# Relative scores of a decoder block as 32-row products inside the projection stage

**Trace summary.** How to read it: one execution, slowest core, us unless ns; L and a number is a source line. 1 busy time by engine, 2 the same in 40 slices (tenths; PEclk the granted TensorE clock), 3 DMA queues, 4 the chain that set the end, 5 groups by cost and what they waited for, 6 DMA issues and landing times. The chain is left out here.

```text
span 1851.5 us, 31111 instructions
## 1 busy us (share of the span) xinstructions
PE 1636.5 (88%) x10440; PEld 1474.5 (80%) x10440; DVE 1158.9 (63%) x1910; ACT 794.5 (43%) x2079; POOL 564.0 (30%) x394
## 2 busy tenths in 40 slices
PE   3999999999857887788778787789999999999998
PEld 3989988999846666666666666589999999999997
DVE  7887885211168988888888988754554444445432
ACT  3334332111167777777777867344222222223211
POOL 3000001000057777777777777422000000000000
PEclk9999998555569999999999999889999999999999
DMA  4545534543388887887787876433101110120010
GB/s 134 139 125 158 154 104 133 169 143 143 120 208 242 233 233 231 240 236 233 230 252 224 248 224 213 129 100 95 50 14 45 29 27 27 28 54 23 14 36 27
DMA packets 182991, 253.24 MB, mean 137 GB/s; under 512 B 79154, under 2 KB 107954, under 8 KB 182526
## 3 DMA queue, kind: packets, MB, share of 16 engines
q1 hardware_dynamic: 182910, 252.17, 46.6%
HBM read 185.77 MB, written 64.72 MB: 135 GB/s over the span
## 5 line engine op out<-in xcount | busy, mean ns | idle before, releaser
L1620 DVE TENSOR_TENSOR arena<-arena,p_pg 128x400 f32<-128x400 f32 x128 | 73.0, 570 | 318.9 <-ACT arena L1520 316.1
L1520 ACT ACTIVATE arena<-p_ph,p_b_col 128x400 f32<-128x400 f32 x128 | 76.0, 594 | 389.4 <-PE p_ph L55 389.2
L1003 POOL TENSOR_TENSOR p_sc<-p_sc,p_rsum 100x400 f32<-100x400 f32 x128 | 150.4, 1203 | 236.0 <-DVE p_rsum L1155 236.0
L1047 ACT ACTIVATE p_sc<-p_sc,p_nmax 100x100 f32<-100x100 f32 x512 | 185.9, 365 | 54.8 <-DVE p_nmax L1105 54.8
L799 PE MATMUL p_pr<-p_rel,p_q_bd 128*128 128x100 f32 x800 | 187.8, 440 | 3.3 <-PEq L326 3.3
L799 PEld LDWEIGHTS p_pr<-p_rel,p_q_bd 128*128 128x128 f32 x800 | 187.6, 331 | 3.8 <-issue 3.8
L53 PE MATMUL p_pout<-p_hg_hi,p_w_lo 128*128 128x400 f32 x512 | 183.2, 358 | 1.0 <-DVE p_hg_lo L1626 0.9
L53 PE MATMUL p_ph<-p_xnt_hi,p_w_lo 128*128 128x400 f32 x512 | 178.8, 349 | 0.0
L54 PE MATMUL p_ph<-p_xnt_lo,p_w_hi 128*128 128x400 f32 x512 | 178.0, 348 | 0.0
L55 PE MATMUL p_ph<-p_xnt_hi,p_w_hi 128*128 128x400 f32 x512 | 177.9, 348 | 0.0
L55 PE MATMUL p_pout<-p_hg_hi,p_w_hi 128*128 128x400 f32 x512 | 176.4, 344 | 0.0
(11 more groups left out here) (232 smaller groups left out, 4284.7 us busy)
## 6 DMA issues: line engine op xcount, KB each, us to landing
p_ct_raw<-in_ctx_t SPq DMA_DIRECT2D x32, 1444.0 KB, 6.4
p_cn_raw<-in_ctx_n SPq DMA_DIRECT2D x32, 1280.0 KB
rel_scratch<-p_rs SPq DMA_DIRECT2D x40, 500.0 KB, 2.6
p_rel<-rel_scratch SPq DMA_DIRECT2D x32, 600.0 KB
p_w_raw<-in_w SPq DMA_DIRECT2D x32, 256.0 KB, 2.7
q_scratch<-p_q SPq DMA_DIRECT2D x8, 800.0 KB, 3.7
k_scratch<-p_k SPq DMA_DIRECT2D x8, 800.0 KB, 6.1
mem_scratch<-arena SPq DMA_DIRECT2D x8, 800.0 KB, 3.8
```

Source lines behind the costliest of these rows:

```text
L1003: nc.gpsimd.tensor_tensor(sc[:, h, :], sc[:, h, :], rsum[:, h].unsqueeze(2).to_broadcast([T, HP, T]), ALU.mult).then_inc(prob_ok, 1)
L1047: last = nc.scalar.activation(sc[:, h, :], sc[:, h, :], ACT.Exp, bias=nmax[:, h:h + 1], scale=SCALE, accum_out=sums[:, h:h + 1])
L1520: nc.scalar.activation(h[:, f % 2, :], p_h[f % 2][:, 0:GT], ACT.Gelu, bias=b1_col[:, f:f + 1]).then_inc(gelu_ok, 1)
L1620: nc.vector.tensor_tensor(h[:, f % 2, :], h[:, f % 2, :], p_g[:, 0:GT], ALU.mult).then_inc(mul_ok, 1)
```

**Timings so far.**

| what | value |
|---|---|
| time, median of three | 1855.58 us |
| profiled execution's own time | 1853.28 us |
| its span | 1851.5 us |
| mean granted clock of TensorE | 0.917 |
| PE busy | 1636.5 us (88%) |
| DVE busy | 1158.9 us (63%) |
| ACT busy | 794.5 us (43%) |
| POOL busy | 564.0 us (30%) |
| HBM read, written | 185.77 MB, 64.72 MB |

**Reference program.**

```python
q, k, v = proj(Wq, bq), proj(Wk, bk), proj(Wv, bv)        # (b, 16, 100, 32)
dist = jnp.arange(s)[:, None] - jnp.arange(s)[None, :]
dist = jnp.clip(dist, -MAX_REL, MAX_REL) + MAX_REL
rel_pos = rel_emb[dist]                                    # (100, 100, 32)
scores = jnp.einsum('bhqd,bhkd->bhqk', q, k)
scores = scores + jnp.einsum('bhqd,qkd->bhqk', q, rel_pos)
scores = scores / np.sqrt(HEAD_DIM).astype(np.float32)
```

**Modification.**

`phase_relate` and its DRAM copy of q by heads are taken out. The projection stage of each group now makes, for each of its 4 sequences, q (32 rows, 100 query positions as the stationary operand) times all 199 vectors, for each of 16 heads, in 2 rounds of 8 products. The four products of a head set use four different strips of 32 rows and four PSUM banks (`p_r`); one set of four banks serves all rounds. ScalarE copies the even rounds out of PSUM (100 partitions x 1592 elements), VectorE the odd ones, into one of two places of `rs`, which is stored as whole rows of 16 x 199 values. The window of 100 is cut when the mix stage loads the row, by a row pitch of RP - 1 in the read. The other PSUM tiles of the stage share a ring of four banks. The loads of the first sequence of the mix stage, and of the output weights, go out in the projection stage. Stage buffers share memory with later ones.

```diff
-REL_STORES = 10
-REL_PLACES = 4
+WR = 2 * T - 1
+RP = NH * WR + 16
+ROUNDS = 2 * GB
...
-        rel_d = dram("rel_scratch", (HG, P, T * T))
+        rel_d = dram("rel_scratch", (B, T * RP))
...
-            phase_relate(nc, sem, x, rel, q_bd0, q_h, q_d, k_d, v_d, mem_d, rel_d, first)
...
+def relative(row, p):
+
+    return row[T - 1:T - 1 + T * (RP - 1)].rearrange("(q r) -> q r", q=T)[p, 0:NH * WR].rearrange(
+        "q (h w) -> q h w", w=WR)[:, :, 0:T]
...
-        p_t = ps("p1_pt", [P, 2, 512])
-        p_mm = ps("p1_pmm", [P, 3, 512])
-        p_den = ps("p1_pden", [P, 512])
-        p_num = ps("p1_pnum", [P, 512])
+        p_r = ps("p1_pr", [P, 4, 512])
+        ring = ps("p1_ring", [P, 4, 512])
...
+        mm_order = ("h0", "h1", "h2", "h3", "h4", "d0", "n0", "h5", "h6", "d1", "n1", "h7", "v0", "d2", "n2", "t0", "t1",
+                    "v1", "v2", "d3", "n3", "t2", "t3", "v3")
+        bank = {name: ring[:, i % 4] for i, name in enumerate(mm_order)}
...
+                def store_r(g, b):
+                    sp.wait_ge(ra_ok, GB * g + b + 1)
+                    sp.wait_ge(rv_ok, GB * g + b + 1)
...
+                    for p in parts(T):
+                        sp.dma_start(to[p, 0:NH * WR], rs[p, b % 2].rearrange("q h w -> q (h w)")).then_inc(st_r[b % 2], DMA)
...
-                    for o in range(1, HG):
-                        sp.dma_start(q_h[o][:, toks].rearrange("p (b t) -> p b t", t=T), q_sb[:, :, o, :]).then_inc(st_q, DMA)
...
-                        sp.dma_start(q_bd0[r, h, rows(g), :], q_sb[r, :, 0, :]).then_inc(st_bd, DMA)
...
+                def relative_out(g, n):
+                    if n % 2:
+                        return
+                    b = n // 2
+                    act.wait_ge(r_ok, ROUNDS * g + n + 1)
+                    if not (first(g) and b < 2):
+                        act.wait_ge(st_r[b % 2], 2 * DMA * (2 * g + b // 2))
+                    nc.scalar.activation(rs[:, b % 2, 0:NH // 2, :].rearrange(
+                        "q (o j) w -> q j o w", j=HP), p_r[0:T, :, 0:2 * WR].rearrange("q j (o w) -> q j o w", o=2),
+                        ACT.Copy).then_inc(ra_ok, 1)
...
+                def relative_out(g, b):
+                    dve.wait_ge(r_ok, ROUNDS * g + 2 * b + 2)
+                    if not (first(g) and b < 2):
+                        dve.wait_ge(st_r[b % 2], 2 * DMA * (2 * g + b // 2))
+                    nc.vector.tensor_copy(rs[:, b % 2, NH // 2:NH, :].rearrange("q (o j) w -> q j o w", j=HP),
+                                          p_r[0:T, :, 0:2 * WR].rearrange("q j (o w) -> q j o w", o=2)).then_inc(rv_ok, 1)
...
                     memory(g, 0)
+                    relative_out(g, 0)
                     if more:
                         normalize(g + 1)
                     memory(g, 1)
+                    relative_out(g, 1)
                     value(g, 0)
                     memory(g, 2)
                     if more:
                         norm_lo(g + 1, 1 - par, range(2))
                     value(g, 1)
+                    relative_out(g, 2)
                     value(g, 2)
                     memory(g, 3)
                     if more:
                         norm_lo(g + 1, 1 - par, range(2, DC))
                     value(g, 3)
+                    relative_out(g, 3)
...
+                def relative_rows(g, n):
+
+                    b, half = n // 2, n % 2
+                    if first(g) and n == 0:
+                        pe.wait_ge(ld_rel, HP * DMA)
+                    pe.wait_ge(q_ok, HG * (g + 1))
+                    if n or not first(g):
+                        pe.wait_ge((rv_ok, ra_ok)[n % 2], GB * g + (n + 1) // 2)
+                    for o in range(2):
+                        for j in range(HP):
+                            r = slice(j * HD, (j + 1) * HD)
+                            last = nc.tensor.matmul(p_r[0:T, j, o * WR:(o + 1) * WR], q_sb[r, b, 2 * half + o, :], rel[r, :],
+                                                    start=True, stop=True)
+                    last.then_inc(r_ok, 1)
...
-                    memory(g, 0)
+                    memory(g, 0, more)
+                    relative_rows(g, 0)
                     head(g, par, HG + 1)
+                    relative_rows(g, 1)
                     head(g, par, HG + 2)
-                    memory(g, 1)
+                    memory(g, 1, more)
+                    relative_rows(g, 2)
                     head(g, par, HG + 3)
-                    value(g, par, 0)
-                    memory(g, 2)
+                    relative_rows(g, 3)
+                    value(g, par, 0, more)
+                    memory(g, 2, more)
+                    relative_rows(g, 4)
                     if more:
                         norm_t(g + 1, range(2))
-                    value(g, par, 1)
-                    value(g, par, 2)
-                    memory(g, 3)
+                    value(g, par, 1, more)
+                    relative_rows(g, 5)
+                    value(g, par, 2, more)
+                    memory(g, 3, more)
+                    relative_rows(g, 6)
                     if more:
                         norm_t(g + 1, range(2, DC))
-                    value(g, par, 3)
+                    value(g, par, 3, more)
+                    relative_rows(g, 7)
...
-                        sp.dma_start(rel[p], heads.rearrange("h (q k) -> q h k", q=T)[p]).then_inc(ld_rel, DMA)
+                        sp.dma_start(rel[p], relative(from_row, p)).then_inc(ld_rel, DMA)
```

More of the change, by code:

```diff
@@ L118, in decoder_block @@
                  "vt": first["vt"][0:T], "xin": first["xin"][0:T], "kt": first["kt"].rearrange("p (g t) -> p g t", t=T)}
[L120 to L125, removed]
-            phase_relate(nc, sem, x, rel, q_bd0, q_h, q_d, k_d, v_d, mem_d, rel_d, first)
         norm = ExpertNorm(nc, sem, outer, x2_d, ident, npow, eps)
         w_raw = outer.enter_context(nc.sbuf_tensor("p4_w_raw", [P, 2, DC * EF // 2], F32))
+        ahead = outer.enter_context(ExitStack())
+        wo_raw = ahead.enter_context(nc.sbuf_tensor("p3_wo_raw", [P, HG, D], F32))
+        bo_row = ahead.enter_context(nc.sbuf_tensor("p3_bo_row", [T, D], F32))
+        ct_raw = ahead.enter_context(nc.sbuf_tensor("p3_ct_raw", [P, DC, C], F32))
+        rel0 = norm.xt[:].rearrange("t b d -> t (b d)")[:, 0:NH * T].rearrange("q (h k) -> q h k", h=NH)
+        first.update(rel=rel0, ct_raw=ct_raw[:], wo_raw=wo_raw[:], bo_row=bo_row[:])
+        phase_project(nc, sem, x, ctx_t, wq_t, bq, wk_t, bk, wv_t, bv, wo_t, bo, mem, z, alpha, rel_rev, ident, gate, npow,
+                      eps, arena, norm, first, rel_d, q_d, k_d, v_d, mem_d)
         def experts_load(sp):
@@ L137, in experts_load @@
                              w1[0].rearrange("(c p) f -> p c f", p=P)[:, cs, :]).then_inc(sem(f"p4_ld_w{n}"), DMA)
-        phase_mix(nc, sem, x, ctx_n, ctx_t, wo_t, bo, ident, gate, npow, eps, first, norm, experts_load, q_d, k_d, v_d,
+        phase_mix(nc, sem, x, ctx_n, ctx_t, ident, gate, npow, eps, first, norm, experts_load, q_d, k_d, v_d,
                   mem_d, rel_d, x2_d)
+        ahead.close()
         phase_experts(nc, sem, w1, b1, w2, b2, w_raw, ident, npow, norm, arena, x2_d, out)
@@ L157, in __init__ @@
         self.rstd, self.ss = sb("rstd", [T, GB]), sb("ss", [T, GB])
-        self.xnt_hi = [sb(f"xnt_hi{n}", [P, DC, GT], F32R) for n in range(2)]
-        self.xnt_lo = [sb(f"xnt_lo{n}", [P, DC, GT], F32R) for n in range(2)]
+        self.xnt1 = sb("xnt1", [P, 2, DC, GT], F32R)
+        self.xnt_hi = [sb("xnt_hi0", [P, DC, GT], F32R), self.xnt1[:, 0]]
+        self.xnt_lo = [sb("xnt_lo0", [P, DC, GT], F32R), self.xnt1[:, 1]]
         self.cn2 = sb("cn2", [E, 1])
@@ L264, in ps @@
             return ctx.enter_context(nc.psum_tensor(name, shape, F32))
-        w_raw = sb("p1_w_raw", [P, 2, DC, D])
         w_hi = sb("p1_w_hi", [P, 3, DC, D], F32R)
         w_lo = sb("p1_w_lo", [P, 3, DC, D], F32R)
+        w_raw = sb("p1_w_raw", [P, 2, DC, D])
+        rel = sb("p1_rel", [P, WR])
+        rs = sb("p1_rs", [T, 2, NH, WR])
         bqk = sb("p1_bqk", [P, 2, HG])
@@ L277, in phase_project @@
         spot = sb("p1_spot", [T, 1])
-        xn = sb("p1_xn", [T, GB, D])
-        xnt_hi = [sb(f"p1_xnt_hi{n}", [P, DC, GT], F32R) for n in range(2)]
-        xnt_lo = [sb(f"p1_xnt_lo{n}", [P, DC, GT], F32R) for n in range(2)]
+        xn = arena[0:T, 0:GB * D].rearrange("t (b d) -> t b d", b=GB)
+        xnt_hi, xnt_lo = norm.xnt_hi[::-1], norm.xnt_lo[::-1]
         q_sb = sb("p1_q", [P, GB, HG, T])
@@ L286, in phase_project @@
         sg_hi, sg_lo = sb("p1_sg_hi", [P, HG, GT], F32R), sb("p1_sg_lo", [P, HG, GT], F32R)
-        mo = arena[:, 0:HG * GT].rearrange("p (b g t) -> p b g t", b=GB, g=HG)
-        sg = [arena[:, (HG + n) * GT:(HG + n + 1) * GT] for n in (0, 1)] + [sb("p1_sg2", [P, GT])[:]]
-        den = arena[:, (HG + 2) * GT:(HG + 4) * GT].rearrange("p (n t) -> p n t", n=2)
```

(147 more changed lines are left out.)

132 lines of the change are left out of this document (23 added, 109 removed).

**After the run.** The kernel now needs 7.4% less time.

The changed kernel takes 1718.46 us (median of four, 1717.84 to 1722.03) against 1857.01 us for the kernel before (median of four, 1855.28 to 1858.82). The ratio is 0.9258 with a 95% interval of 0.9241 to 0.9275: about 138 us less. The prediction was 1702 us, with 1678 to 1732. The profiled execution took 1717.84 us at a span of 1715.9 us, so it can be compared mark by mark with the 1851.5 us of before.

The account below looks back on a forecast made before the run. TensorE was taken to bound both touched stages: 1855.6 us, less 192 for the relative stage, plus 32 for rounds, plus 12 for waits, less 6 at the mix stage start, gives about 1702 us, range 1678 to 1732.

Parts of the forecast that it names:

- about 192 us: Relative stage, taken to lie wholly on the path: removing it and the 2 us after it saves about 192 us.
- 0.5 us for a round of 8 products: Projection stage, TensorE: two sets of four and a fill make 0.5 us a round, 32 us for 64 rounds.
- The price of one set of four: Projection stage, TensorE: four products on four row strips, 199 columns, taken as 0.18 us from the mix stage's scores.
- the fixed price of a round: Projection stage, TensorE: a fill of 0.15 us in each round, beside its two sets of four.
- 12 us for TensorE waiting on the one set of banks: Projection stage: TensorE at times waits for a copy out of PSUM, 1.5 us a group, 12 us in all.
- 6 us for the earlier load of the relative scores: Mix stage start: the first sum waits 9.50 us for relative scores; loading them earlier saves 6 us.
- The rival that had the strips not overlap at all: Projection stage: no strip overlap, rounds wait for copy and store, 3 us or more each; about 1860 us; slower given 0.03.
- the 154 us that the prediction took off: Whole kernel: the forecast's net saving, from 1855.6 us before to about 1702 us.

**Why the prediction was right, with several of its terms mis-sized.**

**What the change removed.** The prediction took away about 192 us: the whole relative stage, in which TensorE's products ran for 187 us at half the clock. That was right. In the profiled executions the stretch from VectorE's last sum of v in the projection stage to the first score product of the mix stage fell from 192.4 to 5.1 us, 187.3 us less. The 5 us left are the last copy and the start of the next stage, which the estimate left out. This is the main cause of the measured 138 us: 187 us of stage are gone, and 65 us of added time in the projection stage come back. A run of the kernel before with a fifth of those products took 1758.16 us instead of 1856.18: TensorE set the stage, and with its work cut the DMA engines, at a share of 1.02, held most of the 85 us that it still took. The change does away with that second bound as well, since the stores now go out beside the products of the projection stage, where the DMA share was 0.51 and is now 0.66, although the kernel writes 80.1 MB instead of 64.7.

**Why the same scores cost TensorE less in the new place.** The prediction did not take this apart. The old stage had 800 instructions of 100 columns. The new rounds have 1024 of 199 columns, but they start in fours, 0.17 us from one four to the next, so the time goes by 256 times 199 columns: 0.64 of the old number. And they run at full clock. In the expert stage of the kernel before, the same kind of product of 400 columns follows its neighbour after 0.34 us at half the clock (1203.59 and 1203.93 us) and after 0.18 us at full clock (1216.95 and 1217.13 us). If the products of the old stage scaled alike, which is an estimate from these rows, they would have taken about 100 us at full clock, so that some 85 of the 187 us were the price of the clock. No run raised the clock in the old stage, so how much a cure for the clock alone would have gained is not shown.

**What a round costs on TensorE.** The prediction said 0.5 us for a round of 8 products, 32 us for 64 rounds. This is the term that failed: a round costs 1.04 us, 67 us in all, read from a group's period of 34.35 us before and 42.71 us after. The price of one set of four, four instructions on the four strips of 32 rows, was right (0.18 us predicted; 0.174 us by a run with half of the products, whose period was 39.92 us). The count was wrong. Each fp32 product is two instructions, so a round has 16 instructions and four sets, not two. It could have been read off before: the score products of the mix stage stand in the trace 1024 times for 32 x 16 products, by the three tiles they write:

```profile
L1211 PE MATMUL p_pup<-arena x512: 247/247/484, 501.7 to 1131.9; 32*100 32x100 f32 x171
L1211 PE MATMUL p_px<-arena x256: 247/247/481, 501.6 to 1131.9; 32*100 32x100 f32 x128
L1211 PE MATMUL p_po<-arena x256: 247/247/484, 501.6 to 1131.9; 32*100 32x100 f32 x128
```

With the four strips taken as running side by side, 0.174 us for 199 columns is 2.1 cycles of 2.4 GHz a column for each of the two instructions, so 4.2 for a product. The Trainium skill's page "FP8 and Floating Point Precision", section "TensorE Precision Notes", puts true fp32 at four passes through the array; the trace agrees with it. And the fixed price of a round was 0.35 us (1.04 less four sets) instead of 0.15. A round cut to one product of 8 columns cost 0.44 us, its own product included, so the fixed price is paid even where hardly anything is computed.

**Waiting for the copies.** The prediction allowed 12 us for TensorE waiting on the one set of banks. There was none. With the copies cut to an eighth the kernel took 1721.38 us and the period stayed at 42.71 us. VectorE had little slack (33 us busy in 40), but the copies of 1.5 and 1.8 us ran in the gaps between one round and the next, while TensorE made projections.

**The start.** The prediction said nothing on it, and 10.5 us were gained there. The kernel before filled the block diagonal buffer with zeros on GpSimd (10.77 us) just when VectorE had to normalize the first group: its four instructions took 12.32 us instead of 1.92, and TensorE's first transposes, which wait for them, began at 24.60 us. The change needs no such buffer. Putting the fill off in the kernel before, by one wait, gave 11 us (ratio 0.9939). The Trainium skill's page "SBUF — State Buffer", section "SBUF: two separate sides", says that VectorE in a mode that uses two ports and GpSimd take turns on a shared pair of ports, for a whole instruction at a time. The traces of the kernel before, as it was and with the fill put off, agree with it: of VectorE's four normalizing instructions the first alone took 10.96 us beside the fill, while a TENSOR_TENSOR beside the moved fill kept its 2.28 us. In which mode the normalizing instruction ran, no run shows.

**The start of the mix stage.** The prediction took 6 us for the earlier load of the relative scores. The stretch to the first attention output became 6.8 us shorter, but 3.9 us were given back behind it. A part of that is probably one more meeting of the same kind, where VectorE's normalization (usually 0.55 us) took 4.96 us beside a GpSimd instruction of 4.74 us; in the kernel before, that GpSimd instruction began at 540.75 us, just as the normalization of 540.29 us was ending, and in the changed kernel it began first:

```profile
401.27 4.74 POOL L979 TENSOR_TENSOR p_ct_lo<-p_ct_raw,p_ct_hi 128x2166 fp32r<-128x2166 f32 x1
401.34 4.96 DVE L1183 TENSOR_SCALAR p_xn<-p_x,p_mv,p_rstd 100x512 f32<-100x512 f32 x1 [2.61 <-POOL p_rstd L1007]
```

**The sum.** The projection stage became 65.3 us longer up to its last sum of v, 33 us more than the 32 us predicted for the rounds: 22 us are the two sets of each round left out, and the rest is the fixed price. Against that stand 12 us of waits that did not come and 10.5 us at the start; the removed stretch and the mix stage make up another 7.5 us or so. Together these are about 18 us, the gap between the 154 us that the prediction took off and the 135.6 us between the two profiled executions. By the medians the time was 16 us above the predicted 1702 us, inside the range. That it came so near is in part luck: a term that was too low by half was offset by waits that did not happen and by a gain at the start that the prediction did not name. The rival that had the strips not overlap at all, for 1860 us, did not occur: 16 instructions of 327 ns take 0.93 us. That the order of the products is not what makes them overlap was shown by exchanging the two loops, which left the period at 42.87 us; what in the array or ahead of it makes the overlap stays open.

**What to carry to other kernels.**

Count instructions, not products, when a row of the trace gives the step between them: an fp32 product stands there twice, and a price per instruction that is right gives half of the time. A stage that one engine sets can hide a second bound behind it: here the DMA traffic, of which most of 85 us was left when the products were cut. Moving the work into a stage where the DMA engines have room and the granted clock is full did away with both, and 67 us of added TensorE time replaced 187 us, although TensorE itself had no room there. Small products put between large ones have a fixed price per round, here 0.35 us; half as many rounds of double length would save 32 x 0.35, about 11 us, as an estimate that no run tested.

**What the runs showed of the hardware that was not expected.**

A fill by GpSimd of 10.77 us stopped VectorE's TENSOR_SCALAR on fp32 for as long as it ran (10.96 us for one of about 0.5), but not a TENSOR_TENSOR (2.28 us with and without). A memset placed where it "costs nothing" on an idle engine cost the whole kernel 10.5 us.

Going from large products of 128 rows to a small one of 32 rows and back cost TensorE 0.45 us for 8 columns of work, at full clock and with nothing to wait for on another engine.

In the relative stage of the kernel before TensorE shows as busy for 40.00 us in 40, and the granted clock was 0.50 all the same. Before it fell, at about 314 us, TensorE had been idle for 3.35 us, up to the first product of the stage at 311.96 us. The products that followed without a gap did not bring it back while the stage lasted; why, no run shows.

In the run with a fifth of the products, 16 DMA engines moved 335 GB/s at a share of 1.02 while rows were stored.
